# A gated two-block model on one core: Gram-matrix attention, the first feed forward's half 1 sent to expert slots through memory, its dense experts by pairs of members

**Profiler page.** One profiled execution on the slowest core, in us unless ns is written; L12 is line 12 of the kernel. 1 busy time (PEld: TensorE's weight loads), 2 busy tenths in 40 slices (PEclk: granted clock), 3 DMA queues, 4 the chain that ended last, 5 costly groups with the idle time before them and its releaser, 6 DMA issues.

```text
span 466.5 us, 8239 instructions
## 1 busy us (share of the span) xinstructions
PE 436.1 (93%) x2328; PEld 242.9 (52%) x2328; DVE 348.4 (75%) x873; ACT 159.2 (34%) x321; POOL 120.7 (26%) x151
## 2 busy tenths in 40 slices
PE   4987696799999998999999999999999999999996
PEld 1443532355444444446665656566656666665664
DVE  5278987787999988878999999956665555555554
ACT  2243255102643302045444443245333333333331
POOL 3397957403335520004344431000000000000000
PEclk9999997899999999999999999999999999999999
DMA  7914510200223400045554532210231222122121
GB/s 203 331 46 160 193 56 0 70 0 11 84 80 105 128 2 0 1 141 186 163 155 145 165 107 71 86 56 16 77 105 67 67 67 67 67 67 67 67 67 46
DMA packets 33300, 41.92 MB, mean 90 GB/s; under 512 B 5628, under 2 KB 20668, under 8 KB 33278
## 3 DMA queue, kind: packets, MB, share of 16 engines
q1 hardware_dynamic: 33116, 41.38, 28.0%
q10 hardware_dynamic: 162, 0.28, 0.2%
HBM read 40.32 MB, written 1.31 MB: 89 GB/s over the span
## 4 chain that ended last, share of the span: by engine, by line
PE 68%; DVE 21%; issue 4%; POOL 4%; ACT 1%; DMA 1%; ACTq 0%; DVEq 0%; POOLq 0%
PE bank L839 37%; PE bank L853 18%; PE bank L755 6%; DVE work L1065 3%; DVE t L1063 3%; POOL gu L364 3%; DVE gu L1039 2%; DVE Z L1082 2%; DVE Z L1087 1%; DVE gu L1010 1%; PE bank L646 1%; POOL rstd L352 1%; DVE XN L956 1%; DMA wk_sb<-in_b_k 1%; PE bank L657 1%
## 5 line engine op out<-in xcount | busy, mean ns | idle before, releaser
L839 PE MATMUL bank<-early,gu 128*128 128x512 f16 x768 | 176.1, 379 | 0.3 <-issue 0.2
L755 PE MATMUL bank<-gu,xg 128*128 128x512 f16 x512 | 117.4, 390 | 7.0 <-ACT xg L410 4.4
L839 PEld LDWEIGHTS bank<-early,gu 128*128 (+1 forms) x768 | 74.9, 98 | 78.5 <-issue 1.6
L853 PE MATMUL bank<-stage_dp,xg 128*128 (+1 forms) x768 | 94.2, 273 | 0.4 <-DVE xg L1249 0.4
L410 ACT ACTIVATE xg<-xg 128x512 f16<-128x512 f32 (+1 forms) x66 | 41.6, 630 | 144.4 <-DVE xg L1243 141.8
L755 PEld LDWEIGHTS bank<-gu,xg 128*128 128x128 f16 x512 | 51.2, 100 | 70.3 <-issue 9.6
L853 PEld LDWEIGHTS bank<-stage_dp,xg 128*128 128x128 f16 x768 | 74.9, 98 | 22.6 <-issue 1.1
L1236 DVE TENSOR_TENSOR xg<-xg,bank 128x512 f32<-128x512 f32 (+1 forms) x66 | 45.1, 683 | 34.8 <-PE bank L839 29.3
L387 POOL TENSOR_TENSOR gu<-stage,gu 128x512 f32 x32 | 37.5, 1172 | 121.2 <-ACT stage_dp L410 121.2
L1249 DVE TENSOR_TENSOR xg<-xg 128x512 f16<-128x512 f32 (+1 forms) x66 | 45.5, 689 | 30.7 <-ACT xg L410 30.4
L1243 DVE TENSOR_TENSOR xg<-xg,early 128x512 f32<-128x512 f32 (+1 forms) x66 | 50.1, 759 | 9.4 <-DVE xg L1236 3.1
(11 more groups left out here) (122 smaller groups left out, 314.8 us busy)
## 6 DMA issues: line engine op xcount, KB each, us to landing
early<-token_weights SPq DMA_DIRECT2D x128, 128.0 KB, 2.8
stage_dp<-in_masks_t SPq DMA_DIRECT2D x8, 1024.0 KB, 7.9
stage<-in_gu_t SPq DMA_DIRECT2D x32, 256.0 KB, 2.7
stage<-in_dp_t SPq DMA_DIRECT2D x32, 128.0 KB, 2.6
X<-in_x SPq DMA_DIRECT2D x4, 256.0 KB, 5.0
out<-X SPq DMA_DIRECT2D x8, 128.0 KB, 2.0
token_weights<-early SPq DMA_DIRECT2D x2, 130.0 KB
early<-in_ctx_t ACTq DMA_DIRECT2D x1, 256.0 KB, 4.8
```

The source lines that it names most:

```text
L755: last = mm(ps_y[k][:, :], xg[:, HT * h + k, s, c, g * P:(g + 1) * P], m16[:, c, bass.ds(bp * 2 + g * MB, 2), :].rearrange("p e o -> p (e ...
L839: last = mm(dst[0:m, :], w, x16[:, h, b, c, :], start=(k == 0), stop=(k == 3 * C - 1))
L853: last = mm(dst, inter16[0:m, s, a, k * P:(k + 1) * P], w, start=(q is None and j == 0 and k % 2 == 0), stop=True, skip_group_check=True)
```

**Starting point.**

- median of three runs: 466.38 us (465.5 to 466.59)
- span of the profiled execution: 466.5 us, 8239 instructions
- busy PE / DVE / ACT / POOL: 436.1 / 348.4 / 159.2 / 120.7 us
- first dense product of the first feed forward: 62.09 us
- last dense product ends, second feed forward begins: 198.3 us
- first `down` of the second feed forward: 206.56 us
- mean granted clock of PE: 0.989

**Reference program.**

```python
x = x + tanh(g_xattn[0]) * attn(layernorm(x), ctx)      # kv = ctx @ Wk.T + b; out = p @ kv; sim = out @ kv.T / 16
                                                        # softmax(layernorm(sim) * gamma + beta)
x = x + tanh(g_ffn[0])   * top1_of_32(layernorm(x))     # y = xn @ (ternary(w) * scale[:, None] * mask_e).T, times top1 weight
x = x + tanh(g_xattn[1]) * mix(ctx, layernorm(x))       # sim of ctx rows, top 76 of 256 a row kept, sigmoid, (A + A.T) / 2
x = x + tanh(g_ffn[1])   * top8_of_64(layernorm(x))     # SwiGLU experts of width 64, and one shared expert
```

**Modification.**

- **Attention.** Instead of multiplying by kv and then by its transpose, the Gram matrix kv kv^T (256 × 256 a batch, with its mean taken out) is computed from the context alone (`gram_of`), and the transposed rows are multiplied by it once (`similar`). The rows aren't normalised first: the row's scale is applied later (`scale_rows` on ACT), its mean is in centred router weights.
- **Masks.** POOL's queue loads them by 16 transfers that convert f32 to f16 on the way; DVE multiplies them by the ternary matrix in f16 (`mask_weights`, 16 operations of 128x1024).
- **First feed forward, half 0.** Dense by groups as before, in 16 blocks of 16 products (`dense`), pairs of members outermost; DVE adds the sums (`dense_rows`).
- **First feed forward, half 1.** Each row is given a rank within its expert (`ranks`, `assign_spares`, `assign_owners`, `assign_slots`), and from it a slot: 32 slots for each expert, and 15 spare blocks of 32 that go to experts with more rows. POOL writes the rows to these slots in memory by four indirect transfers (`scatter`). SP copies the masks of the 15 spare blocks' owners beside each other (`load_spares`) and reads the sorted rows (`load_rows`). PE transposes them (`routed_x`) and multiplies each 32 rows by their own expert's matrix (`experts`, 6 pieces of 32 products, M = 32, N = 256). ACT copies the results, which go to memory, and POOL gathers each row's result (`gather`).
- **Half 0's tail** stands on DVE behind the last dense block. On PE, its transposes stand behind the six pieces.
- **Second feed forward.** Ten pairs (KEPT) are split before it and 22 in it. The rounds of the top 76 for half 1's tiles, and half 1's tail, are spread over its steps 2 to 25 of half 0.

The core of the diff:

```diff
-            def load_masks(bp):
-                    sp.dma_start(mask_stage[:, bp % 2, c, :, :],
-                                 mask_d[:, c, :, bp, :]).then_inc(mask_in[bp % 2], 16)
+            def load_spares():
+                sp.wait_ge(owner_set, 1)
+                sp.wait_ge(mask_ready, MB)
+                for j in range(SPARE):
+                    e = sp.value_load(spare_e[0:1, j:j + 1], min_val=0, max_val=E0 - 1)
+                    sp.dma_start(wov[:, j, :, :], m16[:, :, bass.ds(e, 1), :].rearrange("p c e o -> p c (e o)")
+                                 ).then_inc(wov_in, 16)
+            def load_rows():
+                sp.wait_ge(row_out, 16 * HT)
+                for k in range(0, ROWS, 3):
+                    sp.dma_start(xs16[:, k:k + 3, :], rows_v[:, k:k + 3, :]).then_inc(xs_in, 16)
...
+            pool.wait_ge(x_in[1], 16)
+            for m in range(MB):
+                for c in range(C):
+                    nc.gpsimd.dma_start(m16_of[:, m, c, :, :], mask_d[:, m, c, :, :]).then_inc(mask_in[m], 16)
...
+            def experts(p):
+                for k in range(2):
+                    for i in range(2 * C):
+                        c, s = i // 2, i % 2
+                        for j in range(4):
+                            e = 4 * (2 * p + k) + j
+                            w = m16[:, c, e, :] if e < E0 else wov[:, min(e - E0, SPARE - 1), c, :]
+                            last = mm(ps_y[p % 2][CAP * j:CAP * (j + 1), k * D:(k + 1) * D],
+                                      xT[:, 2 * p + k, c, s, CAP * j:CAP * (j + 1)], w,
+                                      start=(i == 0), stop=(i == 2 * C - 1), skip_group_check=True)
...
-            experts0(1, 0, find=3)
-            experts0(1, 1, after={
...
+            for i in range(6, 15):
+                dense_rows(i, 2)
+                find(4)
+            find(max(0, HT * (2 * ROUNDS - 1) - used[0]))
+            dense_rows(15)
+            rows_scale(0, *tiles_of(0))
+            rows_add(*tiles_of(0))
+            rows_moments(0)
+            for t in range(HT):
+                adjacency(t)
+            rows_affine(0)
+            rows_sym(0, 0)
+            rows_sym(0, 1)
+            rows_mix(0)
+            rows_moments(0)
+            find(2)
+            rows_normalise(0)
+            lows(0)
+            top_find(0)
+            top_weigh(0)
...
+            for n in range(2, NS):
+                s = (n + 1) % 2
+                gate_up(n, s)
+                find(2)
...
+                low_step(n, s)
+                find(2)
```

**Outcome.** Faster: a run takes 2.8% less time than it did.

The changed kernel takes 454.31 us (median of four runs, 450.37 to 455.0) against 465.94 for the kernel before on the same chips: ratio 0.972, 95% interval 0.967 to 0.977. Forecast were 459 and a range of 446 to 480. The profiled execution took 454.2 us and has a span of 452.5; in every execution for which both are on record the time is 1.7 to 2.1 us above the span, so traces are compared by spans here and kernels by medians.

The account below looks back on a forecast made before the run. PE was taken to bound both feed forwards, and a chain the changed kernel: first down product at 188.0, plus 1.9 restart, 9.5 DVE excess and 259.9 for the rest gave 459.3 us, range 446 to 480.

Parts of the forecast that it names:

- the way to the routed transposes: PE through the dense blocks to its first routed transpose, before block 14: reached at about 125 us.
- Start: Attention up to the first dense block: half 0's rows about 6 us later, block at about 60 us instead of 62.1.
- mask products: DVE's 16 products of masks early on: between 0.65 and 1.3 us each, taken as 1.0, 16 us in all.
- Wait for the routed rows: Before block 14: 15 spare copies at 1.4 us, rows land at about 133, PE waits 8 us, block 15 ends about 143.
- Experts: Six routed pieces after block 15: 24.6 us serially, 13 to 15 four abreast and bounded by ACT; 15.6 taken.
- Nearer the second: Choice of 15.6 us for the six pieces, nearer the four-abreast end (13 to 15) than the serial 24.6.
- The rival's half of it: Faster rival: spare copy 0.6 us, PE without wait, pieces four abreast bounded by ACT, kernel at 449; chance 0.22.
- Tail of half 0: Behind the last piece, symmetric adjacency to end of router: 13.4 us as in the earlier trace, logits done at 172.7.
- Second feed forward: From the down product: 259.9 us plus 9.5 for DVE's excess in steps 2 to 20 and 1.9 for PE's slower restart.
- POOL was free: POOL rival: mask transfers delay the root from 1.75 us each, slower kernel from 2.3, 479 at 3; chance 0.15.
- The spares: Spares' chain rival: copies above 1.4 us cost 1.5 us per 0.1, slower than before from 2.0, 477 at 2.6; chance 0.17.
- No change: Rival: spare copies at 1.6 us add 3, an unabsorbed DVE excess 3.8, kernel at 466; chance 0.06.

Follow-up runs that it names:

- e1: Changed kernel with SP reading the routed rows before copying the 15 spare experts: 439.22 us against 454.31.
- e5: Changed kernel with all 192 narrow products writing one group of 32 result partitions instead of four: 466.1 us, ratio 1.000 to the kernel before.
- e10: Changed kernel with rows first, 34 top-76 operations in tail waits, 40 from step 7, POOL's root and ACT's router copies earlier, 50 unread PE products: 432.86 us.

**Why the prediction was right, and what was mis-sized.**

**The direction and the chain** were right: PE's work left the first feed forward, and what remained is a chain of half 0's tail with a wait for the routed rows in it, a first down product much earlier than before (27.8 us) and a second feed forward longer by 13.8, of which 11.4 had been forecast. The number was helped by luck. Up to the end the terms were too long by 15.8 us (the way to the routed transposes 9.7, the pieces 5.4, the rest small) and too short by 9.0 (the wait 3.2, the tail 3.3, the second feed forward 2.4, the rest small), and what is left of that is 6.8: a span of 459.3 for 452.5. And 459.3 was set beside the median of 466.38 as if both were times: a time is some 2 us above its span, so the forecast was nearer to 461.

**Start.** Too late by 8.8 us, the largest miss. Half 0's rows were ready at 38.2 (35.68 + 2.50), as early as before (38.1) and not 6 us later. The walk priced attention's passes at 0.52 us by the earlier trace rows; half 0's 16 took 0.41, which makes 1.8 us of the six. (The 16 at 0.23 are half 1's and don't stand in half 0's way.) Where the walk lost the other 4 us isn't on record. The last 2.8 us came behind the rows; mask products at 0.685, near the lower bound of the forecast, helped DVE there. Busy times of the changed kernel around the sorts of passes (columns as in the earlier trace rows):

```profile
6.40:18.70 12.30, 12.23 (x26) 6.04 (x27) 7.48 (x25) 3.72 (x7) 12.18 (x16) 1.00 0.81 156
18.70:25.20 6.50, 6.50 (x18) 4.98 (x18) 1.52 (x3) 0.92 (x2) 0.00 (x0) 1.00 1.25 258
30.30:34.10 3.80, 3.73 (x17) 3.04 (x17) 3.13 (x16) 3.10 (x11) 0.00 (x0) 1.00 1.46 204
```

The mean granted clock is 1.00 in all three, so these rows don't tell the slow passes from the fast ones. The form of the product isn't the reason: L737 took 0.52 us a pass at 15.84 and 0.25 at 27.05, and PE had worked with hardly a gap since 6.4. In the kernel before, PE waits 0.5 to 1.3 us at five places between 13 and 38.5 us, and the passes still cost 0.52 at the end (timeline, PE):

```profile
38.51 2.07 PE L657 MATMUL bank<-early 64*128 64x256 f32 x4 [0.47 <-ACT early L410]
```

That work without a gap halves the price fits both traces, but no run tested it.

**Wait for the routed rows.** Mechanism and unit price were right, 1.34 for 1.4. PE came 9.7 us sooner than forecast and SP's chain, waiting for two loads of pairs first, 8.8, and the 15 copies took 0.9 less; that cancels. The wait was 3.2 us longer because the read of the routed rows was: PE waits for all four loads, which arrive 8.2 us after SP's last spare copy (118.34 to 126.55) and not 5. e1 shows that the order of two calls on SP costs 15 us.

**Experts.** Mis-sized by 5.4 us: 10.2 for 15.6. "Nearer the second" was still too cautious. The rival's half of it, four abreast and ACT as the bound, is what happened (a piece every 1.96 us beside 1.06 of PE); its other half, no wait, did not.

**Tail of half 0.** 3.3 us too short. The 13.4 us were read where PE was at full speed; here the router took 1.8 more, POOL's root stood behind low halves of pairs, and ACT's copies behind high halves.

**Second feed forward.** The sum was 2.4 us short, and the reason only half right. 2.9 us are the first down product and the projection at the slower rate, 2.74 and 4.40 instead of 1.47 and 2.75 (forecast 1.9). 8.7 us are PE's waits for DVE, of which 0.4 was there before. The prediction took 9.5, spread over steps 2 to 20 at 4.4 us each. In these steps most keep 3.90 and the waits come to 5.1, of which the one at 228 is ACT's; the waits of 203 to 211 stand where half 1's scale, sum and norm meet the top 76 (with the adjacency they were 10.4 of the 13.3 us that the prediction counted). Another 3.2 us stand behind step 20, at half 1's mixing sum and second norm, which the sum had at nothing. So a fair size came from a place that is half wrong. Of the other 2.6 us, 2.0 are the slower transposes and products behind the last of these waits (1.40, 2.77 and 3.13 us, where the kernel before has 1.04, 1.47 and 2.75); 0.6 stays open.

The rivals: POOL was free at 18.6, ahead of the 28.4 at which its root was due (the prediction put that at 35). The spares cost 1.34 and not 2. "No change" would have come with the narrow products in turn, which e5 put at 466 us.

The best version found, e10, takes 432.86 us (ratio 0.928, 0.923 to 0.933), 21 us below the changed kernel; 15 of them are e1's two lines.

**What to carry to other kernels.**

When work is moved behind a transfer, write down everything that stands ahead of that transfer in its queue, and ask which consumer needs which result first: here the rows were needed two dense blocks and four pieces, 17 us, before the spares, and the queue had them the other way round. A wait costs its length and the slower block behind it, but only where the engine that waits is the one that sets the end: making it faster between waits for other engines gave about 1 us here, twice. Where an engine has become the second limit, look at the steps in which its extra work stands together, not at the sum of it, and at what it waits for itself: one of its waits was a third engine's.

**What the runs showed of the hardware that was not expected.**

- Narrow products into four groups of 32 result partitions run 3.5 times as fast as into one (1.06 and 3.67 us for 32 of 256 columns), in either order of issue.
- A converting transfer from POOL's queue costs POOL 0.76 us for 512 KB read and 0.72 for half of it; 16 of them in a row landed a median of 23.1 us after their issue.
- A copy whose address SP first reads into a register costs 1.34 us; an issue with the address already there took 0.60 by the earlier trace rows.
- PE passes of the same form took 0.52 and 0.25 us within the first 30 us, at a mean granted clock of 1.00 throughout.
